# Spherical conversion by half angles inside stage A's programs, in eight pieces, and score matmuls in pairs

## What was changed

The conversion's own block is gone. Its work now stands at the end of stage A's ScalarE and VectorE programs, in eight pieces of 960 columns. ScalarE's part is interleaved with the tail's gather: each piece of the conversion waits until its own four batches are gathered, and only the last piece needs the last batches. The buffers are tiles of stage A that are free by then.

The arithmetic differs. Instead of min, max, quotient, arctangent and a repair of the quadrant, it takes the tangent of the half angle: z / (sxy + rho) for theta, and y / (|x| + sxy) for phi, with the sign of x folded into y. Both quotients come from one reciprocal of the product of the two denominators. A quarter turn is added to phi's half angle where x is negative. The planes hold half angles, so the matrix of the first layer is doubled in those columns; theta and phi have changed planes. The sums of the planes are taken by the same instructions that write them last, and the weights of the small layers are loaded at the kernel's start.

In `scores` of stage A the two mask matmuls of a tile now come first, and then the two matmuls of keys and queries. The members of each pair write to different halves of the partitions (64 each).

```diff
@@ -51,7 +52,8 @@
 SIGN = -(1 << 31)
 RING = 4
 SLOPE = 0.2
-DEN_FLOOR = 1e-11
+STRETCHES = 8
+SW = N // STRETCHES
 
 
 _at = {}
@@ -133,12 +135,17 @@
         idx_all = held("idx_all", [P, N], U16)
         stats_all = held("stats_all", [P, B, 2])
         last_bn = held("last_bn", [P, 2])
-        stage_a(nc, x, ctx, mask, w_in, b_in, w_out, b_out, consts, y_dram, cst, con, planes, idx_all, stats_all)
-        stage_b(nc, con, planes, last_bn, w1, g1, b1, w2, g2, b2, w3, g3, b3)
+        sums = held("sums", [P, 3, STRETCHES])
+        wts = dict(w1b=held("w1b", [P, 6, 2, 3]), gb1=held("gb1", [P, 2, 6]), w2b=held("w2b", [P, 3, 6]),
+                   gb2=held("gb2", [P, 2, 3]), w3b=held("w3b", [P, 3]), gb3=held("gb3", [P, 2]))
+        weights = (w1, g1, b1, w2, g2, b2, w3, g3, b3)
+        stage_a(nc, x, ctx, mask, w_in, b_in, w_out, b_out, consts, y_dram, cst, con, planes, idx_all, stats_all,
+                sums, wts, weights)
+        stage_b(nc, con, planes, sums, last_bn, wts)
         stage_e(nc, con, planes, idx_all, stats_all, last_bn, y_dram, out)
 
 
-def stage_a(nc, x, ctx, mask, w_in, b_in, w_out, b_out, consts, y_dram, cst, con, planes, idx_all, stats_all):
+def stage_a(nc, x, ctx, mask, w_in, b_in, w_out, b_out, consts, y_dram, cst, con, planes, idx_all, stats_all, sums, wts, weights):
     OHR = 3
     XR = 97
     with ExitStack() as st:
...
@@ -269,6 +283,18 @@
         TAIL = misc_base(B) - 5
         SPLITS = 4
         SETUPS = 12
+
+        STRETCH_B = B // STRETCHES
+        SUMMED, DIVIDED, MASKED = 6, 7, 3
+        xy_rows = sq[:, 0:SW], x_s[:, 0:SW], pd_sb[:, 0, 0:SW]
+        root_rows = (kz[:].rearrange("p a e h k -> p (a e h k)").rearrange("p (r w) -> p r w", r=2)[:, :, 0:SW],
+                     ctx_s[:, :, 0:SW], pd_sb[:, 1:3, 0:SW])
+        phi_den = (vz[:].rearrange("p c o -> p (c o)")[:, 0:SW], maskb[:, 0, 0:SW])
+        theta_den = (sS[:].rearrange("p a h k -> p (a h k)")[:, 0:SW], maskb[:, 1, 0:SW])
+
+        def plane(c, i):
+
+            return planes[:, i, bass.ts(c, SW)]
 
         def batches(eng, emit):
 
@@ -306,6 +332,19 @@
 
             load_ctx(0, 0)
             load_mask(0, 0)
+
+            def spread(ap, n):
+                return ap.rearrange("(o n) -> o n", o=1).to_broadcast([P, n])
+
+            w1, g1, b1, w2, g2, b2, w3, g3, b3 = weights
+            sp.dma_start(wts["w1b"][:].rearrange("p a b c -> p (a b c)"), spread(w1.rearrange("a b -> (a b)"), 36)).then_inc(weights_landed, 16)
+            sp.dma_start(wts["w2b"][:].rearrange("p a b -> p (a b)"), spread(w2.rearrange("a b -> (a b)"), 18)).then_inc(weights_landed, 16)
+            sp.dma_start(wts["w3b"][:], spread(w3.rearrange("a b -> (a b)"), 3)).then_inc(weights_landed, 16)
+            for tile, gb, n in (("gb1", (g1, b1), 6), ("gb2", (g2, b2), 3), ("gb3", (g3, b3), 1)):
+                for i in range(2):
+                    at = bass.ts(i, n)
+                    sp.dma_start(wts[tile][:].rearrange("p a b -> p (a b)")[:, at] if n > 1 else wts[tile][:, i:i + 1],
+                                 spread(gb[i], n)).then_inc(weights_landed, 16)
 
             def emit(b, j, par, first, last):
                 if not last:
...
@@ -407,12 +447,12 @@
                 if t == 0:
                     pe.wait_ge(minv_ready, b + 1)
                 for e in range(2):
-                    ch = 2 * (t % QT) + e
                     keys = minv[:, par, (2 * t + e) * CHUNK:(2 * t + e + 1) * CHUNK]
                     nc.tensor.matmul(s_ps[64 * e:64 * e + 64], negs[MASKS],
                                      keys.rearrange("p (o k) -> p o k", o=1).to_broadcast([32, HEADS, CHUNK]),
                                      start=True, stop=False)
-                    m = nc.tensor.matmul(s_ps[64 * e:64 * e + 64], qs[:, bass.ts(ch, CHUNK)], kz[:, t % 2, e],
+                for e in range(2):
+                    m = nc.tensor.matmul(s_ps[64 * e:64 * e + 64], qs[:, bass.ts(2 * (t % QT) + e, CHUNK)], kz[:, t % 2, e],
                                          start=False, stop=True)
                 m.then_inc(s_ready, 1)
...
@@ -727,9 +767,63 @@
             turned_probs(tail)
             values(tail, TILES - 1)
             rows(tail, B - 1, 1)
-            for q in range(QUADS):
-                bits(tail)
-                gather(B - 1, q, 0, K)
+
+            def piece(g):
+                q, k = divmod(g * GK, K)
+                if k == 0:
+                    bits(tail)
+                gather(B - 1, q, k, k + GK)
+
+            def squares_of(c):
+
+                act.wait_ge(g_done, (c + 1) * STRETCH_B * NG)
+                if c >= 3:
+                    act.wait_ge(sph_masked, (c - 2) * MASKED)
+                elif c == 2:
+                    act.wait_ge(topk_done, B * TILES)
+                elif c == 1:
+                    act.wait_ge(y_ready, B * 2)
+                nc.scalar.activation(root_rows[c % 3][:, 0, :], plane(c, 0), ACT.Square).then_inc(sph_squared, 1)
+                nc.scalar.activation(xy_rows[c % 3], plane(c, 1), ACT.Square).then_inc(sph_squared, 1)
+                nc.scalar.activation(root_rows[c % 3][:, 1, :], plane(c, 2), ACT.Square).then_inc(sph_squared, 1)
+                if c >= 2:
+                    act.wait_ge(sph_divided, (c - 2) * DIVIDED + 5)
+                nc.scalar.activation(phi_den[c % 2], plane(c, 0), ACT.Abs).then_inc(sph_squared, 1)
+
+            def roots(c):
+                act.wait_ge(sph_summed, c * SUMMED + 5)
+                if c >= 2:
+                    act.wait_ge(sph_divided, (c - 1) * DIVIDED)
+                elif c == 1:
+                    act.wait_ge(y_ready, B * 2)
+                act.wait_ge(sph_squared, c * 4 + 4)
+                nc.scalar.activation(theta_den[c % 2], root_rows[c % 3][:, 0, :], ACT.Sqrt).then_inc(sph_rooted, 1)
+                nc.scalar.activation(plane(c, 0), root_rows[c % 3][:, 1, :], ACT.Sqrt, accum_out=sums[:, 0, c:c + 1]).then_inc(sph_rooted, 1)
+
+            def angles(c):
+                act.wait_ge(sph_divided, (c + 1) * DIVIDED)
+                ratios = planes[:, 1:3, bass.ts(c, SW)]
+                nc.scalar.activation(ratios, ratios, ACT.Arctan).then_inc(sph_turned, 1)
+
+            piece(0)
+            piece(1)
+            squares_of(0)
+            piece(2)
+            piece(3)
+            squares_of(1)
+            roots(0)
+            pieces_in = ((4,), (5,), (6, 7), (8, 9), (10, 11))
+            for c in range(STRETCHES):
+                if c > 0:
+                    angles(c - 1)
+                if c + 1 < STRETCHES:
+                    roots(c + 1)
+                if c < len(pieces_in):
+                    for g in pieces_in[c]:
+                        piece(g)
+                if c + 2 < STRETCHES:
+                    squares_of(c + 2)
+            angles(STRETCHES - 1)
 
         STEPS = TILES * 7
 
@@ -833,6 +927,71 @@
             inverse(B * TILES - 1, TILES - 1)
             digits(B - 1, 1, 1)
             row_stats(B - 1, 1)
+
+            def sums_of(c):
+                x_, y_ = plane(c, 0).bitcast(I32), plane(c, 1).bitcast(I32)
+                yy, xx, zz = xy_rows[c % 3], root_rows[c % 3][:, 0, :], root_rows[c % 3][:, 1, :]
+                at = c * SUMMED
+                dve.wait_ge(sph_squared, c * 4 + 2)
+                nc.vector.tensor_tensor(xx, xx, yy, ALU.add).then_inc(sph_summed, 1)
+                dve.wait_ge(sph_squared, c * 4 + 3)
+                nc.vector.scalar_tensor_tensor(y_, x_, SIGN, y_, ALU.bitwise_and, ALU.bitwise_xor).then_inc(sph_summed, 1)
+                dve.wait_ge(sph_summed, at + 1)
+                nc.vector.tensor_tensor(zz, xx, zz, ALU.add).then_inc(sph_summed, 1)
+                nc.vector.tensor_scalar(yy, x_, 0, -PI / 2, ALU.is_lt, ALU.mult).then_inc(sph_summed, 1)
+                dve.wait_ge(sph_summed, at + 3)
+                nc.vector.tensor_scalar(root_rows[c % 3], root_rows[c % 3], BELOW_TINY, None, ALU.max).then_inc(sph_summed, 1)
+                dve.wait_ge(sph_summed, at + 4)
+                quarter = yy.bitcast(I32)
+                nc.vector.scalar_tensor_tensor(quarter, y_, SIGN, quarter, ALU.bitwise_and, ALU.bitwise_xor).then_inc(sph_summed, 1)
+
+            def turn_of(c):
+
+                dve.wait_ge(sph_turned, c + 1)
+                dve.wait_ge(sph_summed, (c + 1) * SUMMED)
+                nc.vector.tensor_tensor(plane(c, 1), plane(c, 1), xy_rows[c % 3], ALU.add).then_inc(sph_masked, 1)
+
+            def theta_of(c):
+                nc.vector.scalar_tensor_tensor(plane(c, 2), root_rows[c % 3][:, 1, :], TINY, plane(c, 2), ALU.is_ge, ALU.mult,
+                                               accum_out=sums[:, 2, c:c + 1]).then_inc(sph_masked, 1)
+
+            def phi_of(c):
+                dve.wait_ge(sph_masked, c * MASKED + 1)
+                nc.vector.scalar_tensor_tensor(plane(c, 1), root_rows[c % 3][:, 0, :], TINY, plane(c, 1), ALU.is_ge, ALU.mult,
```

(143 more changed lines are left out.)

31 lines of the change are left out of this document (removed).

## What the kernel has to compute

```python
q = k = v = ctx                                    # (32, 128, 1024), chunks of 64, 8 heads of 16
scores = einsum('bnqhd,bnkhd->bnhqk', qh, kh) * scale + where(km > 0, 0.0, NEG)
y = norm(out_proj(softmax(scores) @ vh) * mask + x)

idx = top_k(2 p.p' - |p|^2 - |p'|^2, 30)           # 30 nearest of 1024 points, for each point
rel = pts[idx] - pts                               # x, y, z of each pair
sxy2 = xr * xr + yr * yr
r2 = sxy2 + zr * zr
rho = sqrt(max(r2, TINY))
sxy = sqrt(max(sxy2, TINY))
theta = arctan2(where(r2 < TINY, 0, zr), where(r2 < TINY, 1, sxy))
phi = arctan2(where(sxy2 < TINY, 0, yr), where(sxy2 < TINY, 1, xr))
sph = stack([rho, theta, phi])
feat = concatenate([sph, sph - mean(sph)])         # 6 features of each pair
h = lrelu(bn(feat @ W1.T)); h = lrelu(bn(h @ W2.T)); h = lrelu(bn(h @ W3.T))
att = softmax(h over the 30)
result = y + einsum('bnkc,bnk->bnc', y[idx], att)
```

## Where the time went without the edit

| | before |
|---|---|
| median of 3 runs | 5834.69 us |
| profiled execution | 5827.65 us, span 5825.8 us |
| busy over the span | PE 79%, PE loads 46%, VectorE 91%, ScalarE 67%, GpSimd 43% |
| 0 to 3865 us (stage A), busy | PE 3193.6, VectorE 3644.5, ScalarE 2757.2, GpSimd 2479.7 us |
| 3865 to 4204 us (conversion), busy | PE 0, VectorE 265.3, ScalarE 114.6, GpSimd 0 us |
| 4204 to 5826 us (rest of B, and E), busy | PE 1420.3, VectorE 1405.2, ScalarE 1030.0, GpSimd 0 us |
| a ScalarE pass over 3840 columns; over 7680 | 3.4 us; 6.6 us |
| a load of a ScalarE table | 1.28 us |

### Its profile

One profiled execution on the slowest core, in us unless ns is written; L12 is line 12 of the kernel. 1 busy time (PEld: TensorE's weight loads), 2 busy tenths in 40 slices (PEclk: granted clock), 3 DMA queues, 4 the chain that ended last, 5 costly groups with the idle time before them and its releaser, 6 DMA issues. The chain is left out here.

```text
span 5825.8 us, 167066 instructions
## 1 busy us (share of the span) xinstructions
PE 4613.9 (79%) x62610; PEld 2686.8 (46%) x63182; DVE 5315.0 (91%) x7589; ACT 3901.7 (67%) x9258; POOL 2479.7 (43%) x3044
## 2 busy tenths in 40 slices
PE   6888888888888888888888888830185799999999
PEld 2444444444444444444444444420032666666666
DVE  7999999999999999999999999947898988888887
ACT  3777777777777777777777777753434666766766
POOL 3566666666667666666666666630000000000000
PEclk7999999999999999999999999965598899999999
DMA  0010001000100001000100010000000000000000
GB/s 30 16 31 17 16 17 31 16 17 17 31 17 16 17 20 27 17 16 17 31 16 17 17 31 16 9 5 0 0 0 0 30 26 30 26 32 30 26 30 26
DMA packets 135652, 114.61 MB, mean 20 GB/s; under 512 B 105328, under 2 KB 105840, under 8 KB 134640
## 3 DMA queue, kind: packets, MB, share of 16 engines
q1 hardware_dynamic: 134768, 102.73, 6.0%
HBM read 69.16 MB, written 33.55 MB: 18 GB/s over the span
## 5 line engine op out<-in xcount | busy, mean ns | idle before, releaser
L559 ACT ACTIVATE ohT<-oh_ps 128x512 bf16<-128x512 f32 x1920 | 1149.4, 614 | 439.9 <-PE oh_ps L453 314.2
L802 DVE MAX8 vals<-pd_sb 128x8 f32<-128x1024 f32 x1024 | 1203.7, 1214 | 138.5 <-ACT pd_sb L559 121.5
L807 DVE FIND_INDEX8 idx<-vals,pd_sb 128x8 uint16<-128x1024 f32 x1024 | 1245.1, 1219 | 0.0
L474 PEld LDWEIGHTS g_ps<-tparts,ohT 128*128 128x128 bf16 x23040 | 847.5, 97 | 343.8 <-issue 81.3
L809 DVE MATCH_REPLACE8 pd_sb<-vals,pd_sb 128x1024 f32<-128x1024 f32 x768 | 928.7, 1209 | 0.0
L474 PE MATMUL g_ps<-tparts,ohT 128*128 128x24 bf16 x23040 | 866.8, 174 | 68.3 <-issue 31.2
L1881 PEld LDWEIGHTS e_a_ps<-planes,e_oh 120*128 120x128 bf16 x24576 | 687.9, 97 | 292.8 <-issue 212.2
L1652 ACT COPY e_at<-e_a_ps 128x512 f32<-128x512 f32 x512 | 542.5, 1059 | 350.5 <-PE e_a_ps L1881 344.6
L1881 PE MATMUL e_a_ps<-planes,e_oh 120*128 120x32 bf16 x24576 | 702.5, 178 | 75.9 <-DVE e_oh L1809 46.8
L378 PE MATMUL pd_ps<-ctx_s 128*128 128x512 f32 x1024 | 639.2, 709 | 68.3 <-ACT pd_sb L559 65.8
L453 PE MATMUL oh_ps<-bitsT,code 128*128 128x512 bf16 x1348 | 549.8, 412 | 162.8 <-ACT bitsT L716 120.8
(11 more groups left out here) (234 smaller groups left out, 6654.0 us busy)
## 6 DMA issues: line engine op xcount, KB each, us to landing
ctx_s<-in_ctx SPq DMA_DIRECT2D x32, 512.0 KB, 4.6
maskb<-in_mask_Bx1x_ff SPq DMA_DIRECT2D x32, 512.0 KB, 6.3
x_s<-in_x SPq DMA_DIRECT2D x32, 512.0 KB, 5.5
y_spill<-y_s SPq DMA_DIRECT2D x32, 512.0 KB, 3.0
e_y<-y_spill SPq DMA_DIRECT2D x32, 512.0 KB, 3.9
out<-e_o SPq DMA_DIRECT2D x64, 256.0 KB, 2.0
table<-in_ctx SPq DMA_DIRECT2D x96, 4.0 KB, 5.9
pd_sb<-in_shape_constants SPq DMA_DIRECT2D x1, 1024.0 KB, 5.2
```

The lines of the kernel that those rows point to most:

```text
L474: m = nc.tensor.matmul(found_ps[gi % 2][:, k % GK, t, :], ohT[:, k % OHR, bass.ts(t, P)], tparts[:, par, part, :], start=(part == 0), stop ...
L559: return nc.scalar.activation(dst, src, func, scale=scale, bias=bias)
L802: nc.vector.max(vals[:, i, :], pd_sb[:, (t + i) % RING, :]).then_inc(topk_step, 1)
L807: found = nc.vector.max_index(idx16[:, par, t + i, 8 * r:8 * r + 8], vals[:, i, :], work)
```

## Measured

New time over old: 0.9533, so faster.

Median of four runs 5561.76 us (5558.79 to 5565.56), against 5834.48 us of the kernel before (5831.51 to 5837.89). The ratio is 0.9533, 95% interval 0.9516 to 0.9549: 273 us, 4.7%, faster. The range of the forecast began at 5600 us.

A forecast was written before the change was run, and what follows sets the result against it. The prediction took VectorE as the limit in stage A and in the conversion: 5834.7 us less 179 (conversion), plus 3 (added work), less 20 (pairs) gives 5639 us; it predicted 5640 us, 5600 to 5672 us in 8 of 10 cases.

The forecast's parts named there:

- added work: Kernel start and stage B: added small passes cost 1 us and the weights' loads a few; 3 us in the sum.
- what the pairs are worth: Stage A's scores: paired matmuls may overlap, sparing TensorE 0.5 to 0.8 us a tile; 20 us expected back.
- waiting for distances: VectorE in stage A's loop: waits only 94.5 us in all, about 3 us a batch; 20 us expected back.
- the conversion is bound by VectorE's own passes: Between stage A and stage B: VectorE bounds the conversion; the 385 us stretch becomes 206 us, 179 us less.
- 24.1 us a piece: Conversion on VectorE: two-input passes 13.9, quotients' multiplication 2.2, single-input passes 1.8, and the reciprocal; eight pieces 193 us.
- wait for late squares: Start of the conversion: ScalarE's first pieces come late behind the gather, 5 us of waiting.
- the wait for the last arctangent: End of the conversion: the last arctangent with its table load adds 3 us.
- leaving the stage: End of stage A, after the conversion: leaving the stage adds 5 us.

## Afterwards

### Why the forecast was wrong

**Main cause of the outcome.** The 273 us have two independent sources, each shown by a kernel with that part alone: the conversion gives 190 us (5640.7 against 5830.7 us) and the paired score matmuls give 85 us (5745.7 against 5830.7 us), and the two ratios, 0.9673 and 0.9856, multiply to the measured 0.9533 within 0.0001. The forecast had 176 us (179 us less 3 us of added work) and 20 us for them and ended at 5640 us, 78 us above the measured 5561.8 us. Four fifths of that miss are the pairs.

**The step that failed: what the pairs are worth.** The forecast said that a pair might overlap and spare TensorE 0.5 to 0.8 us a tile, and that of VectorE's 94.5 us of waiting for distances 20 us would come back. Measured, the pairs spare TensorE 1.35 us a tile, the waiting falls by 80 us, and the pairs alone are worth 85 us. Both factors of the term were too small.

- The overlap is complete. Two mask matmuls take the 0.40 us of one and two key matmuls the 1.08 us of one, so that a tile's scores go from 2.7 to 1.35 us. The measure for it stood in the trace before: 32 matmul passes of 128 columns on alternating halves took 2.03 us, 0.5 ns a column, against 1.04 ns for the lone score pass. That factor of two, applied to the whole 2.7 us, gives the 1.35 us. The forecast had the factor and took only 0.5 to 0.8 us of it, without a reason.
- The waiting nearly disappears: from 94.5 to 14.5 us, and stage A ends 82 us earlier. The forecast took a fifth of the 94.5 us, without a reason. Even its own 0.5 to 0.8 us a tile would have brought more: with the conversion in place, 0.35 us spared (keys issued twice, against the old order) brought 23 us and 1.0 us spared (masks issued twice) 68 to 73 us, so an estimate between these two is 35 to 55 us. VectorE is busy 96.5% of stage A's steady part before (2896.29 of 3000 us), but what TensorE is late with is not spread evenly: the 43 waits come once or twice in a batch of some 117 us, 1.1 to 4.6 us each. The timeline of PE in the kernel before shows the place of one of the longest:

```profile
930.11 0.40 PE L412 MATMUL s_ps<-xp,negs 32*64 32x512 bf16 x1 [0.21 <-ACT sS L698]
...
935.83 1.13 PE L539 MATMUL mi_ps<-oT,wT 128*128 128x512 f32 x2 [0.17 <-ACT oT L559]
936.88 2.02 PE L396 MATMUL mi_ps<-wT,ctx_s 128*64 128x128 f32 x32
...
942.95 0.38 PE L380 MATMUL pd_ps<-xp,ones 97*128 97x512 bf16 x1
```

The timeline of VectorE there:

```profile
945.52 1.23 DVE L802 MAX8 vals<-pd_sb 128x8 f32<-128x1024 f32 x1 [4.29 <-ACT pd_sb L559]
```

In the tile where the output projection (1.13 us) and the value projection (2.02 us) join the scores, TensorE has hardly a gap from 930 to 943 us, the second half of the distances is done at 943.3 us and moved by ScalarE behind the eight exponentials of a tile, and VectorE stands 4.29 us. At the same place in the changed kernel it stands 0.92 us:

```profile
925.62 1.23 DVE L896 MAX8 vals<-pd_sb 128x8 f32<-128x1024 f32 x1 [0.92 <-ACT pd_sb L599]
```

Only 14.5 us of waiting are left in the whole of stage A. That it is TensorE's time and not the new order of the instructions was shown by issuing the key pair twice: with the order and the semaphores unchanged and 1.0 us more on each tile the kernel took 5617.7 us, 56 us more, and VectorE's waits were back at 75.6 us. With only the mask pair doubled (0.33 us a tile) the waits were 25.3 us. So the waits grow with TensorE's time, faster above 0.33 us than below.

The Trainium skill, "TensorE: Matmul & The Clock Gate", section "Why this matters for your kernels", says that matmuls with few output rows run concurrently where each writes to its own column group, the start partition of the output choosing the group. By that rule, the trace agrees: outputs at partitions 0 and 64, two at the price of one. What the traces add is that in the old order the keys of the first half and the mask of the second, which also write to different halves, did not overlap: the mask began at 2010.79 us, 1.01 us after the keys of the first half (2009.78 us), about when the 1.07 us of their two passes were over.

**The step that held: the conversion is bound by VectorE's own passes.** The forecast built the new stretch from 24.1 us a piece and got 206 us; it measured 197.4 us. VectorE is busy 192 of its 197 us where before it was busy 265 of 385. The window of the kernel before (length, busy of PE, PE loads, VectorE, ScalarE, GpSimd, granted clock, DMA):

```profile
3819.00:4204.00 385.00, 25.84 (x557) 19.71 (x565) 265.43 (x79) 145.16 (x94) 31.70 (x57) 0.54 0.00 0
```

The window of the changed kernel, the same columns:

```profile
3737.00:3934.00 197.00, 35.58 (x630) 23.02 (x630) 192.07 (x144) 107.04 (x135) 50.44 (x57) 0.54 0.00 1
```

So of 188 us, 73 are VectorE's work that went and 115 its idle time. Before, 44 us passed idle from VectorE's last instruction of stage A to its first of the conversion, while the gather ended and the stage was left; the rest is ScalarE's turns within each chunk, the sums of two planes at its end and a second change of block. A piece in the middle came out at 22.86 us instead of 24.1 us, as two starts in a row show in the timeline of VectorE of the changed kernel:

```profile
3793.63 1.15 DVE L936 TENSOR_TENSOR kz<-kz,sq 128x960 f32<-128x960 f32 x1
...
3808.24 6.15 DVE L982 RECIPROCAL sS<-sS 128x960 f32<-128x960 f32 x1
3814.42 2.16 DVE L985 TENSOR_TENSOR planes<-planes,sS 128x1920 f32<-128x1920 f32 x1
3816.49 1.15 DVE L936 TENSOR_TENSOR ctx_s<-ctx_s,x_s 128x960 f32<-128x960 f32 x1
```

Passes that don't wait for one another start 1.07 us apart, less than the 1.15 us that each lasts; the forecast added up lengths (1.16 us) where it should have added up starts. The wait for late squares, put at 5 us, was 1.6 us, the wait for the last arctangent, put at 3 us, 1.9 us, and leaving the stage, put at 5 us, 0.3 us. Against these savings stand some 8 us that the forecast didn't have: VectorE's passes are slower where GpSimd's gather runs beside them.

Two runs divide the conversion's gain. With the tail's whole gather ahead of the conversion the kernel took 5592.9 us, so the overlap with the gather is worth 31 us of the 188. With a reciprocal for each denominator it took 5575.5 us and the stretch was 16 us longer, so the shared reciprocal, which by itself takes 49 us of reciprocals away, is worth a third of that after the extra multiplications. The remaining 141 us are the half-angle form with its fewer passes, the pipelining of ScalarE against VectorE, the sums taken along and the block that went; those were not separated.

**What was small.** The forecast put 3 us on the start and on stage B's added passes. From stage B's statistics to the end the kernel takes 4.9 us more (1626.4 against 1621.6 us). Of these, 0.7 us are the added small passes ahead of the first matrix. The other 4 us stay open and aren't clear of scatter: the same part took 1619.5 us with the pairs alone, and 1614.3 to 1628.9 us in the changed kernel and five others with the same code there.

### What to carry to other kernels

An engine that is busy 84% of the time beside a busier one can still cost time, if its work comes in lumps: look for the waits of the bottleneck by their place in the period, not at the mean, and price a saving on the engine that is late there by what those waits sum to (here 94.5 us of waits, of which 80 came back). When small matmuls write to different partition halves, put equal ones next to each other; whether they overlap can be read beforehand from any group of the same kernel that already alternates. For a chain of VectorE passes add the distances between starts, not the lengths, and count one reciprocal of 6.1 us against the 1.07 us passes that are needed to share it.

### What the runs showed of the hardware

VectorE and GpSimd slow each other where they meet. In the changed kernel GpSimd's gather runs beside the conversion. A two-input pass of VectorE there, in its timeline:

```profile
3743.60 2.09 DVE L946 SCALAR_TENSOR_TENSOR sq<-planes,sq 128x960 int32<-128x960 int32 x1
```

GpSimd's timeline of the changed kernel, at the same place and beside the first reciprocal (3760.87 to 3767.02 us):

```profile
3738.02 3.96 POOL L1045 TENSOR_TENSOR gsb<-gsb 128x240 f32<-128x240 f32 x3
...
3761.91 1.57 POOL L1045 TENSOR_TENSOR gsb<-gsb 128x240 f32<-128x240 f32 x3
```

The pass lasts 2.09 us instead of 1.15 us, and GpSimd's three additions 3.96 us where beside the one-input reciprocal they take 1.57 us. Over the stretch from stage A's statistics to stage B's VectorE is busy 192.1 us with the gather beside it and 184.1 us when the whole gather was done ahead of the conversion. One input alone doesn't spare a pass, though. In the kernel with a reciprocal for each denominator a one-input pass that takes 1.15 us elsewhere met the gather, in VectorE's timeline:

```profile
3748.23 2.08 DVE L943 TENSOR_SCALAR ctx_s<-ctx_s 128x1920 f32<-128x1920 f32 x1
```

The Trainium skill, "GPSIMD Engine Reference", section "Key points", says that GpSimd shares its SBUF interfaces with VectorE and that the two contend where VectorE's instruction has two SBUF inputs or is in a 2-port perf mode. By the first part, the trace agrees, with the 2.09 us and the 3.96 us above on one side and, beside the one-input reciprocal, 1.57 us and an unchanged 6.15 us on the other. Whether the one-input pass of 2.08 us is a case of the second part isn't shown by the traces.

TensorE's granted clock fell as its work did. It is the number ahead of the last two in a window. The kernel before, 480:3480 us:

```profile
480.00:3480.00 3000.00, 2514.42 (x28533) 1353.25 (x28986) 2896.29 (x4301) 2185.18 (x6494) 1967.84 (x2415) 0.93 0.07 20
```

The kernel before with the pairs alone, the same window:

```profile
480.00:3480.00 3000.00, 2360.97 (x29257) 1360.73 (x29715) 2964.90 (x4408) 2238.76 (x6644) 2020.39 (x2476) 0.90 0.08 21
```

The changed kernel, the same window:

```profile
480.00:3480.00 3000.00, 2431.91 (x29697) 1361.12 (x29694) 2962.42 (x4404) 2237.55 (x6638) 2019.09 (x2474) 0.90 0.08 21
```

The first two rows have some 455 matmuls fewer than weight loads, records that the trace lacks, and the third has them all, so busy times are compared between the first two: with TensorE busy for 2514 of the 3000 us its mean granted clock is 0.93, with 2361 us it is 0.90. With the key pair doubled it is 2489 us, with as many records lacking, and 0.93 again. What a stretch at the lower of the two levels costs is in the timeline of PE of the changed kernel, the same two matmuls after a gap of 1.28 us that ended at 1997.04 us, where the granted clock is 0.50 (1999.0 to 2000.5 us), and again 3 us later, where it is 1.00 (2001.9 to 2003.0 us):

```profile
1998.94 1.94 PE L418 MATMUL pd_ps<-ctx_s 128*128 128x512 f32 x2
...
2001.88 1.13 PE L418 MATMUL pd_ps<-ctx_s 128*128 128x512 f32 x2 [0.27 <-ACT pd_sb L599]
```

So a little of what the pairs save is given back as time at the lower level. How much isn't shown; the 82 us by which stage A ends earlier are what is left.
